# Scores of a batch one place later, and shorter VectorE operations, in a graph attention and max kernel on one core

**Profile.** How to read it: one execution, slowest core, us unless ns; L and a number is a source line. 1 busy time by engine, 2 the same in 40 slices (tenths; PEclk the granted TensorE clock), 3 DMA queues, 4 the chain that set the end, 5 groups by cost and what they waited for, 6 DMA issues and landing times. The chain is left out here.

```text
span 518.2 us, 9162 instructions
## 1 busy us (share of the span) xinstructions
PE 358.3 (69%) x2522; PEld 258.8 (50%) x2522; DVE 368.0 (71%) x1433; ACT 225.3 (43%) x721; POOL 332.1 (64%) x359
## 2 busy tenths in 40 slices
PE   0928575859898979776658552566677776677674
PEld 0825142426664647466647552344555555455553
DVE  6996985779689789898678665456556556565653
ACT  0643040312334163535335044456556556566552
POOL 6964535442777766777777602777777777777771
PEclk9978577778987979896658676589877778877867
DMA  7974999999999999722222101121222222222221
GB/s 269 424 307 151 382 410 382 372 356 386 333 402 412 414 407 417 260 57 57 62 54 69 38 32 51 43 56 52 62 55 64 68 61 63 77 67 73 71 68 44
DMA packets 27861, 96.21 MB, mean 186 GB/s; under 512 B 6624, under 2 KB 13152, under 8 KB 19616
## 3 DMA queue, kind: packets, MB, share of 16 engines
q1 hardware_dynamic: 15360, 71.51, 34.5%
q0 software_dynamic: 9344, 19.75, 15.0%
q10 hardware_dynamic: 3104, 4.33, 2.3%
HBM read 89.14 MB, written 6.42 MB: 184 GB/s over the span
## 5 line engine op out<-in xcount | busy, mean ns | idle before, releaser
L687 POOL DMA_INDIRECT G<-wh_table,idx x146 | 152.1, 1042 | 97.9 <-DVE idx L1203 55.2
L1398 POOL DMA_INDIRECT G<-h_table,idx x146 | 138.2, 946 | 49.1 <-issue 40.2
L1484 DVE TENSOR_TENSOR_SCAN S<-Fl,S,psf 128x128 f32<-128x128 f32 x107 | 51.3, 479 | 63.7 <-PE psf L1443 57.0
L1443 PE MATMUL psf<-identf,G 128*128 128x128 f32 x146 | 55.3, 379 | 55.0 <-DMA G<-h_table,idx 53.5
L840 PE MATMUL psf<-adjf,packw 128*128 128x512 f16 x256 | 75.2, 434 | 17.6 <-DMA adjf<-in_adj_dram 17.5
L1458 PE MATMUL psf<-Sb,OL 128*128 128x128 f32 x292 | 74.3, 346 | 0.2 <-DVE rows_out L1508 0.2
L1422 ACT COPY Sb<-psf 128x128 f32<-128x128 f32 x146 | 38.9, 267 | 73.6 <-PE psf L1449 72.9
L1443 PEld LDWEIGHTS psf<-identf,G 128*128 128x128 f32 x146 | 23.7, 162 | 87.2 <-DMA G<-h_table,idx 85.2
L1408 ACT ACTIVATE dg<-identb,keep 128x128 bf16<-128x128 bf16 x146 | 58.9, 404 | 2.6 <-PEq L470 2.6
L1458 PEld LDWEIGHTS psf<-Sb,OL 128*128 128x128 f32 x292 | 57.6, 245 | 2.1 <-ACT Sb L1422 0.4
L957 PE MATMUL psf<-G,OQ 128*128 128x132 f32 x292 | 45.7, 309 | 12.9 <-DVE G L1265 12.9
(11 more groups left out here) (162 smaller groups left out, 641.3 us busy)
## 6 DMA issues: line engine op xcount, KB each, us to landing
adjf<-in_adj_dram SPq DMA_DIRECT2D x64, 1024.0 KB, 13.0
G<-wh_table,idx POOLq DMA_INDIRECT x146
G<-h_table,idx POOLq DMA_INDIRECT x146, 2.5
out_dram<-rows_out SPq DMA_DIRECT2D x32, 64.0 KB
wh_table<-OQ ACTq DMA_DIRECT2D x7, 272.0 KB, 8.4
h_table<-h1b ACTq DMA_DIRECT2D x3, 384.0 KB
xsf<-in_x_dram SPq DMA_DIRECT2D x2, 512.0 KB, 9.7
xsf<-in_x_dram SPq DMA_DIRECT2D x2, 256.0 KB, 4.6
```

What stands on the lines that cost most here:

```text
L687: pool.indirect_dma_start(G[:, plan.at[k] + b, :], None, wh_table, bass.IndirectOffsetOnAxis(ap=idx[:, n:n + 1], axis=0)).then_inc(gathere ...
L1398: pool.indirect_dma_start(G1[:, n % NG, :], None, h1_table, bass.IndirectOffsetOnAxis(ap=idx[:, n:n + 1], axis=0)).then_inc(found[n % NG], 16)
L1443: nc.tensor.transpose(ps[:, 1 + m % 2, 0:P], G1[:, m % NG, :], ident[:, :]).then_inc(tr_done, 1)
L1484: V.tensor_tensor_scan(S[:, n % 5, :], Fl[:, n % 3, :], ps[:, 1 + n % 2, 0:P], start, ALU.mult, ALU.max).then_inc(scan_done, 1)
```

**Timings so far.**

| | before |
|---|---|
| median of 3 runs | 521.74 us |
| the profiled execution, its own time | 519.95 us |
| its span | 518.2 us |
| VectorE busy | 368.0 us (71%) |
| TensorE busy | 358.3 us (69%) |
| GpSimd busy | 332.1 us (64%) |
| ScalarE busy | 225.3 us (43%) |

**Task.**

```python
h = maximum(layernorm(x), 0)
Wh = (h @ W).reshape(N, 4, 32)
e = s_src[:, None, :] + s_dst[None, :, :]        # s_src, s_dst: Wh times the halves of a
e = where(e >= 0, e, 0.2 * e); e = where(adj > 0, e, NEG_INF)
x = x + elu(einsum('ijh,jhd->ihd', softmax(e, axis=1), Wh))
h = maximum(layernorm(x), 0)
x = x + where(any(adj != 0), max over neighbours j of h[j], 0)
```

**Change tried.** Scores of batch k-1 in place k become scores of batch k-2, and everything that follows (maxima, weights, aggregation, ELU, store) also comes one place later, so there are 14 places where there were 13. Buffers for `valid`, `eq` and the gather semaphores get one more copy. The distance `|2q+1 - ...|` is scaled by one over the row's count, so that a one-hot tile is a comparison with the constant 1, made for half a batch at a time, and `near` holds a whole batch. Positions `kq` come in one operation for all units of a size, the index in two after the shift, and the ELU's "-1" is left out of `xs` (the layer norm isn't changed by it) and added in the last operation of the kernel. On TensorE the transposes of `Rm` (`turn`) come after the aggregation, on ScalarE their copies after the sums. A slot of `Rm` is written again after its last reader `max_back`, not after the aggregation.

```diff
@@ -505,15 +505,15 @@
...
-        valid = sbl("valid", [P, 3, UK])
+        valid = sbl("valid", [P, 4, UK])
         mid = sbl("mid", [P, U])
-        half_n = sbl("half_n", [P, U])
+        per_n = sbl("per_n", [P, U])
...
-        gat_need, tot = [], [0, 0]
+        gat_need, tot = [], [0, 0, 0]
         for k in range(NBT):
-            tot[k % 2] += 16 * plan.size[k]
-            gat_need.append(tot[k % 2])
+            tot[k % 3] += 16 * plan.size[k]
...
-            nc.gpsimd.affine_select(out=tri[:, :], in_=tri[:, :], compare_op=ALU.is_gt, fill=0.0,
+            ch.step(nc.gpsimd.affine_select(out=tri[:, :], in_=tri[:, :], compare_op=ALU.is_ge, fill=0.0,
+                                            base=0, pattern=[[1, P]], channel_multiplier=-1))
+            nc.gpsimd.affine_select(out=tri[:, :], in_=tri[:, :], compare_op=ALU.not_equal, fill=0.5,
                                     base=0, pattern=[[1, P]], channel_multiplier=-1).then_inc(consts, 1)
...
             def distances(k):
                 for u in range(len(plan.batches[k])):
-                    n, B = plan.unit0[k] + u, plan.batches[k][u][5]
+                    at, B = plan.off[k][u] * P, plan.batches[k][u][5]
                     act.wait_ge(mid_ready, k + 1)
-                    if n >= NN:
-                        act.wait_ge(r_ready, n - NN + 1)
-                    nc.scalar.activation(near[:, n % NN, 0:B * P], iota2[:, 0:B * P], ACT.Abs, bias=mid[:, u:u + 1], scale=0.5).then_inc(near_ready, 1)
+                    if k:
+                        act.wait_ge(r_ready, plan.unit0[k])
+                    nc.scalar.activation(near[:, at:at + B * P], iota2[:, 0:B * P], ACT.Abs, bias=mid[:, u:u + 1],
+                                         scale=per_n[:, u:u + 1]).then_inc(near_ready, 1)
...
-            for k in range(NBT + 3):
-                elus(k - 3)
-                diagonals(k - 2)
+            for k in range(NBT + 4):
+                elus(k - 4)
+                diagonals(k - 3)
...
-                exponentials(k - 2)
-                if k < NBT:
-                    one_hots(k)
+                exponentials(k - 3)
...
-                sums_out(k - 2)
+                sums_out(k - 3)
+                if k < NBT:
+                    one_hots(k)
                 sum_words_to(words_done(k, 2))
-                if k <= NBT:
-                    h1_out(k - 3)
+                if k <= NBT + 1:
+                    h1_out(k - 4)
                 sum_words_to(words_done(k, 3))
...
-            for k in range(NBT + 2):
+            for k in range(NBT + 3):
                 if k < NBT:
                     offsets(k)
-                max_back(k - 2)
+                max_back(k - 3)
                 if k < NBT:
                     select(k)
+                if k < 3:
                     turn(k)
                 if k == 0:
                     means()
                 pack_to(words_free(k, 0))
                 pack_to(words_free(k, 1))
-                if k == NBT:
-                    aggregate(k - 2, slice(0, 3))
-                    scores_by_row(k - 1)
-                    aggregate(k - 2, slice(3, None))
+                if k == NBT + 1:
+                    aggregate(k - 3, slice(0, 3))
+                    scores_by_row(k - 2)
+                    aggregate(k - 3, slice(3, None))
                 else:
-                    aggregate(k - 2)
-                    if 0 <= k - 1 < NBT:
-                        scores_by_row(k - 1)
+                    aggregate(k - 3)
+                    if 3 <= k < NBT:
+                        turn(k)
+                    if 0 <= k - 2 < NBT:
+                        scores_by_row(k - 2)
                 pack_to(words_free(k, 3))
...
                 if k:
                     dve.wait_ge(sel_done, k)
+                if k:
+                    dve.wait_ge(near_ready, plan.unit0[k])
+                dve.wait_ge(x_ready, k + 1)
+                n = mark(V.tensor_scalar(per_n[:, 0:nu], Xk[:, :, K + 1], 0.5, None, ALU.max))
+                need(n)
+                mark(V.reciprocal(per_n[:, 0:nu], per_n[:, 0:nu]))
+                n = ch.n
                 for h in range(3):
                     s_k = s3[:, h, t0:t0 + 1, :].broadcast_to([P, nu, H]) if batch[0][2] > 1 else s3[:, h, t0:t0 + nu, :]
                     mark(V.tensor_copy(Xh[h][:, :, own:wide] if h < 2 else s3b[:, 0:nu, :], s_k))
+                need(n)
                 dve.wait_ge(off_done, k + 1)
                 off = ps[:, 2, 512 - nu:512]
-                if k:
-                    dve.wait_ge(near_ready, plan.unit0[k])
-                V.scalar_tensor_tensor(out=mid[:, 0:nu], in0=Xk[:, :, K + 1], scalar=-0.5, in1=off, op0=ALU.mult, op1=ALU.subtract
+                V.scalar_tensor_tensor(out=mid[:, 0:nu], in0=off, scalar=-2.0, in1=per_n[:, 0:nu], op0=ALU.mult, op1=ALU.mult
                                        ).then_inc(mid_ready, 1)
-                n = mark(V.tensor_copy(Xk[:, :, K], off))
-                m = mark(V.tensor_scalar(half_n[:, 0:nu], Xk[:, :, K + 1], 0.5, None, ALU.mult))
+                n = mark(V.scalar_tensor_tensor(out=Xk[:, :, K], in0=Xk[:, :, K + 1], scalar=-0.5, in1=off, op0=ALU.mult, op1=ALU.add))
                 if plan.free_after[k] >= 0:
-                    dve.wait_ge(agg_done, plan.tiles(plan.free_after[k])[-1] + 1)
+                    dve.wait_ge(mback_done, plan.free_after[k])
                 yield
                 need(n)
                 yield from apart(V.tensor_copy(Xh[0][:, :, 0:own], Xk[:, :, 0:own]))
                 V.tensor_tensor(Xh[1][:, :, 0:own], Xk[:, :, 0:own], Xh[0][:, :, 0:own], ALU.subtract).then_inc(xb_ready, 1)
-                need(m)
-                for u in range(nu):
-                    B = batch[u][5]
-                    n = plan.unit0[k] + u
-                    at = plan.at[k] + plan.off[k][u]
+                for us in ([range(nu)] if nu < 3 else [range(0, nu // 2), range(nu // 2, nu)]):
+                    B0 = plan.off[k][us[0]]
+                    B1 = plan.off[k][us[-1]] + batch[us[-1]][5]
                     yield
-                    dve.wait_ge(near_ready, n + 1)
-                    V.tensor_scalar(Rm[:, at:at + B, :].rearrange("p b q -> p (b q)"), near[:, n % NN, 0:B * P], half_n[:, u:u + 1], None,
-                                    ALU.is_lt).then_inc(r_ready, 1)
+                    dve.wait_ge(near_ready, plan.unit0[k] + us[-1] + 1)
+                    V.tensor_scalar(Rm[:, plan.at[k] + B0:plan.at[k] + B1, :].rearrange("p b q -> p (b q)"), near[:, B0 * P:B1 * P], 1.0, None,
+                                    ALU.is_lt).then_inc(r_ready, len(us))
...
-                for u, unit in enumerate(batch):
-                    ub = slice(plan.block0[k] + plan.off[k][u], plan.block0[k] + plan.off[k][u] + unit[5])
-                    n = mark(V.tensor_tensor(kq[:, ub], qpos[:, 0:unit[5]], meta[:, ub, 0], ALU.subtract))
+                for B, run in itertools.groupby(range(nu), lambda u: batch[u][5]):
+                    run = list(run)
+                    nr, b0 = len(run), plan.block0[k] + plan.off[k][run[0]]
+                    ub = slice(b0, b0 + nr * B)
+                    n = mark(V.tensor_tensor(kq[:, ub].rearrange("p (u b) -> p u b", u=nr),
+                                             qpos[:, 0:B].rearrange("p (o b) -> p o b", o=1).broadcast_to([P, nr, B]),
+                                             meta[:, ub, 0].rearrange("p (u b) -> p u b", u=nr), ALU.subtract))
...
-                mark(V.tensor_scalar(high[:, bl].bitcast(I32), jq[:, 0, 0:S].bitcast(I32), 255 << 23, None, ALU.bitwise_and))
-                n = mark(V.tensor_copy(jq[:, 1, 0:S].bitcast(I32), jq[:, 0, 0:S]))
-                m = mark(V.tensor_scalar(jq[:, 2, 0:S].bitcast(I32), jq[:, 0, 0:S].bitcast(I32), 23, None, ALU.logical_shift_right))
+                n = mark(V.tensor_scalar(high[:, bl].bitcast(I32), jq[:, 0, 0:S].bitcast(I32), 255 << 23, None, ALU.bitwise_and))
+                m = mark(V.tensor_scalar(jq[:, 1, 0:S].bitcast(I32), jq[:, 0, 0:S].bitcast(I32), 23, 9,
+                                         ALU.logical_shift_right, ALU.logical_shift_left))
                 yield
                 need(n)
-                yield from apart(V.tensor_scalar(jq[:, 3, 0:S].bitcast(I32), jq[:, 1, 0:S].bitcast(I32), C - 1, None, ALU.bitwise_and))
-                yield from apart(V.scalar_tensor_tensor(out=jq[:, 4, 0:S], in0=jq[:, 2, 0:S].bitcast(I32), scalar=float(C),
-                                            in1=jq[:, 3, 0:S].bitcast(I32), op0=ALU.mult, op1=ALU.add))
-                V.tensor_scalar(idx[:, bl], jq[:, 4, 0:S], -float((127 + 9) * C), 0.0, ALU.add, ALU.max).then_inc(idx_ready, 1)
+                yield from apart(V.scalar_tensor_tensor(out=jq[:, 2, 0:S], in0=jq[:, 0, 0:S], scalar=-float((127 + 9) * C),
+                                                        in1=high[:, bl], op0=ALU.add, op1=ALU.subtract))
+                need(m)
```

(82 more changed lines are left out.)

**Outcome.** The kernel now needs 3.0% more time.

The changed kernel takes 538.97 us (median of 10 runs, 533.74 to 545.22 us) against 521.81 us before (10 runs): a ratio of 1.030, 95% interval 1.027 to 1.034. It is slower by 17 us.

The account below looks back on a forecast made before the run. DMA was taken to bound the adjacency stream, VectorE the part after it, GpSimd's gathers the last stage. An added place (+16 us) against savings of 5, 5, 4 and 5 us gave about -3 us: 518.5 us, range 509 to 527.

Parts of the forecast that it names:

- The added place: In the drain after the adjacency stream: one more place costs its full length, +16 us.
- The model place of before: The drain place of the old trace, from 278.9 to about 296 us, from which the +16 us was read.
- Lighter places with batches of three tiles: In the two places that still extract, finish, maxima and weighing fall to earlier, partly smaller batches: about -5 us.
- no waits for gathers: Later scores find their gathers landed; of 8.8 us waited in all, some 5 us after the stream is saved: -5 us.
- Shorter operations: On VectorE after the stream, fewer operations for ELU, subtractions, index and one-hot tiles: estimated -4 us.
- The stream's last place left sooner: At the stream's end, the last place has less to do, so VectorE leaves it closer to the last adjacency tile: -5 us.
- The prediction's rival: Drain place costs 16 us, DMA-set stream end no sooner, low-clock TensorE delays maxima: about 529 us; slower by over 1%: 0.18.
- its two uncertain credits of 4 and 5 us: The savings booked for shorter operations after the stream (-4 us) and for leaving the stream's last place sooner (-5 us).

**Why the prediction was wrong.**

The main cause of the outcome is the fourteenth place. The kernel is a chain of places, each a fixed sequence of hand-overs between VectorE, TensorE, ScalarE and GpSimd, and the change adds one. The changed schedule with the old operations took 538.07 us against 521.87 us before, the whole of the loss. Cut at the last index, the part behind it grew from 48.0 to 72.0 us, 13.5 us of it VectorE's work that had stood ahead of the last index (6.4 us of it in the stream) and 10.5 us idle time. There are two full places there, of 18.2 and 20.5 us, where there was one of 18.3 us. With a place without new edges put elsewhere the kernel was as slow: at place 5 inside the adjacency stream it took 542.4 us, there with words taken like in any other place 539.4 us, and as the first place after the stream 544.7 us; that place alone took 16.9, 18.0 and 15.4 us. These three kernels also give back part of the gain (scores wait for gathers again, 3.9 to 6.6 us), so their whole loss isn't the place's. No run has the new order of TensorE and ScalarE or the earlier release of `Rm` with 13 places; in the kernel of 539.4 us the ordinary places were no longer than before (147.5 us against 151.7 for the same batches), which leaves them at most the 6 us by which the stretch behind the last index grew there.

Point by point, against the sum of the prediction (16 - 5 - 5 - 4 - 5 = -3 us):

- The added place, forecast at +16 us from one place of the trace before. This term was mis-sized: the stretch behind the last index grew by 24 us. The model place of before ran from 278.9 to about 296 us; from scores to scores it took 18.3 us. With the schedule alone two places take 18.2 and 20.5 us, 20.4 us more, and the rest up to the last stage 33.5 us where it took 29.8. In this stretch VectorE waits 8.2 us for the aggregation's sums (3.5 before), 4.7 of them in one place, since no extraction and no edges are left to stand between weighing and the next finish.
- Lighter places with batches of three tiles (-5 us) and no waits for gathers (-5 us): right in sum. From the index of batch 7 to the last it took 43.8 us instead of 53.8, with 5.2 us less work and 4.8 us less idle time, 3.1 us of that waits for gathers; in the whole kernel that wait went from 8.8 us to nothing.
- Shorter operations (-4 us): nothing. Alone they gave 522.52 us, 1.002 (0.998 to 1.006) of the time before, with 12.8 us less of VectorE's busy time. One-hot tiles by half batches saved 5.0 us of work and waited 8.1 us longer for ScalarE. Busy time was taken for time on the path. The Trainium skill, in "VectorE: DVE Perf Modes", section "The TRN2 errata", says that an operation reading from SBUF pays a fixed cost per instruction, once for a large tile and each time for small ones; the traces agree (a one-hot operation of 1152 elements a partition takes 0.46 us, one of 384 took 0.32 us). Merging does save that, but it was not on the path here.
- The stream's last place left sooner (-5 us): this step failed in sign. The index of batch 7 came 3.3 us later with the schedule alone, though VectorE had 6.4 us less to do up to there. The prediction said itself that work taken out of the places in the stream shortens little, and then booked 5 us for it. Up to there VectorE's waits for the offsets from TensorE grew from 9.7 to 18.3 us and those for packed words from 4.2 to 8.1 us, more than the work and the 4.0 us of gather waits that went. The index came at 225.7 to 231.5 us in every run that has the changed places in the stream, and at 222.4 and 224.2 us in the two profiles with the old schedule; three of the kernels don't differ up to there and lie between 226.5 and 231.5 us, so the size of 3.3 us is within what executions differ by, and only that nothing was gained is shown. Why TensorE came later with offsets and words was not isolated. The profile shows its aggregation of the first tile's 24 blocks, with transposes and sums by row behind it, keep packing away for 11 us in place 4 of the changed kernel (8 us without the transposes in place 3 before), and DMA dip to some 250 GB/s right after.
- The prediction's rival (the place costs its full 16 us and the stream's end doesn't come sooner, 529 us) had the mechanism and fell 10 us short, as it kept the savings.

The predicted range of 509 to 527 us had no room for the sum without its two uncertain credits of 4 and 5 us, which gives 528 us; with those at zero and the place at its measured 24 us the same sum gives 521.8 + 24 - 10 = 536 us.

**What to carry to other kernels.**

In a software pipeline across engines, one more place costs the latency of its whole chain of hand-overs, not its share of busy time; it pays only if the waits that it removes in all places together (here 9 us) are longer than that chain (an empty place alone took 15 to 18 us here). Read a place's price off the stretch from one event to the same event of the next batch, in the part where nothing else is left to fill its waits, and expect it longer there than in the trace before (here 24 us where 16 had been read). Merging operations into fewer, longer ones saves busy time but delays the first of them until all its inputs are there; count both.

**What the runs showed that was not expected.**

A place with nothing to extract and half of VectorE's time idle still took 16.9 to 18.0 us in the middle of the stream, and one after the stream 15.4 us. The extra place at the end, at place 8, or at place 5 with and without words gave times within 6 us of each other (539.0 to 544.7 us), though the last three have scores one place behind again after it. Putting the maxima first in the drained places, the order that the last two places have, cost 8 us more (546.8 against 539.0 us): VectorE then has nothing to do beside the 36 matmuls between scores and maxima, and behind the last index its waits ahead of the maxima went from 6.3 to 15.8 us. And TensorE, after 5.0 to 6.3 us without work, began the aggregation at a granted clock of 0.50 in every such place behind the last index: twice before the change, three times with the changed schedule.
